# Two-layer graph network, one core: softmax statistics kept within a partition, head rows picked on TensorE, paired LayerNorm statistics

**Trace summary.** The page is one execution under the profiler, slowest core; times in us unless marked ns, Lnnn a source line. Parts: engine busy times, 40 slices in busy tenths (PEclk is TensorE's granted clock), DMA queues, the critical chain, the costliest instruction groups (busy, mean ns, idle before and its releaser), DMA issues. The chain is left out here.

```text
span 1607.1 us, 24168 instructions
## 1 busy us (share of the span) xinstructions
PE 872.6 (54%) x4875; PEld 622.1 (39%) x4875; DVE 1152.3 (72%) x4016; ACT 718.6 (45%) x1966; POOL 1147.4 (71%) x993
## 2 busy tenths in 40 slices
PE   0878777877778700000000066677677676777772
PEld 0656555655556500000000034444444444444441
DVE  3898898889888889888888655555556555665551
ACT  0788888888888921333333222222222222222220
POOL 5777777777777302777777648888888888888884
PEclk9999999999999955555555568888899888998887
DMA  8467777777777522555455313333333333333332
GB/s 273 133 206 217 231 211 222 216 226 209 221 224 222 177 85 72 163 161 157 149 161 161 121 48 47 51 49 52 49 51 51 49 49 49 50 49 49 49 41 23
DMA packets 177908, 201.94 MB, mean 126 GB/s; under 512 B 22201, under 2 KB 130876, under 8 KB 177743
## 3 DMA queue, kind: packets, MB, share of 16 engines
q1 hardware_dynamic: 119565, 122.87, 23.4%
q0 software_dynamic: 56496, 71.75, 22.7%
q10 hardware_dynamic: 1810, 6.93, 1.3%
HBM read 90.69 MB, written 109.84 MB: 125 GB/s over the span
## 5 line engine op out<-in xcount | busy, mean ns | idle before, releaser
L1061 POOL DMA_INDIRECT out_dram<-BD,sx x196 | 212.5, 1084 | 165.6 <-DVE BD L977 92.4
L1119 POOL DMA_INDIRECT XE<-out_dram,ixs x196 | 210.1, 1072 | 70.0 <-issue 54.4
L1232 DVE TENSOR_SCALAR XN<-bank,bwc 128x128 f32<-128x128 f32 x196 | 55.2, 344 | 238.7 <-PE bank L1364 238.7
L667 ACT ACTIVATE BD<-BD,nmr,rstd 128x128 f32<-128x128 f32 x392 | 171.4, 491 | 65.6 <-DVE nmr L556 65.6
L1133 POOL DMA_INDIRECT out_dram<-BS,sx x100 | 161.1, 1611 | 44.5 <-issue 39.1
L1133 POOL DMA_INDIRECT out_dram<-TS,sx x96 | 154.1, 1605 | 36.3 <-issue 26.9
L1027 PE MATMUL bank<-H,XN 128*128 128x128 f32 x2 | 0.8, 502 | 301.4 <-DVE BD L973 301.4
L725 PE MATMUL bank<-ident,BD 128*128 128x128 f32 x588 | 107.9, 295 | 77.0 <-DVE BD L549 74.8
L1345 PE MATMUL bank<-ident,XE 128*128 128x128 f32 x196 | 41.6, 349 | 181.8 <-DMA XE<-out_dram,ixs 181.8
L737 PE MATMUL bank<-wes,TS 128*128 128x132 f32 x392 | 100.8, 340 | 72.4 <-ACT TS L678 71.0
L1279 ACT ACTIVATE XN<-bank,b1c 128x512 f32<-128x512 f32 x49 | 33.7, 687 | 204.8 <-PE bank L1356 204.8
(11 more groups left out here) (222 smaller groups left out, 2935.7 us busy)
## 6 DMA issues: line engine op xcount, KB each, us to landing
out_dram<-BD SPq DMA_DIRECT2D x98, 512.0 KB, 3.0
base_rows<-BD SPq DMA_DIRECT2D x49, 256.0 KB, 3.7
BD<-base_rows SPq DMA_DIRECT2D x49, 256.0 KB, 3.2
H<-BD SPq DMA_DIRECT2D x49, 256.0 KB, 3.2
XE<-in_x_dram SPq DMA_DIRECT2D x13, 512.0 KB, 6.5
BD<-bond_rows SPq DMA_DIRECT2D x49, 128.0 KB, 2.1
bond_rows<-in_edge_attr_dram ACTq DMA_DIRECT2D x1, 6250.0 KB, 23.9
XN<-in_x_dram SPq DMA_DIRECT2D x12, 512.0 KB, 6.1
```

The source lines that it names most:

```text
L667: last = nc.scalar.activation(OT[u][:, g, w:w + D], OT[u][:, g, w + D:w + 2 * D], ACT.Relu, bias=nmr[:, slot, t:t + 1], scale=rstd[:, slot ...
L1061: pool.indirect_dma_start(out, bass.IndirectOffsetOnAxis(sx[:, u, c:c + 1], 0), RO4[u][:, c, :], None, bounds_check=lim, oob_is_err=False) ...
L1119: pool.indirect_dma_start(XS4[u][:, c, :], None, halves, bass.IndirectOffsetOnAxis(ixs[:, u, c:c + 1], 0), bounds_check=lim, oob_is_err=Fa ...
L1232: last = nc.vector.tensor_scalar(MS[:, c * D:(c + 1) * D], bM[:, c * D:(c + 1) * D], bwc[:, u % 2, c:c + 1], None, ALU.mult)
```

**Starting point.**

| | before |
|---|---|
| median of three runs | 1609.76 us |
| the profiled execution's own time | 1608.86 us |
| its span in the profile | 1607.1 us |
| mean granted TensorE clock, share of full speed | 0.818 |
| busy: PE / DVE / ACT / POOL | 872.6 / 1152.3 / 718.6 / 1147.4 us |
| last row addition of the first stage ends | 570.5 us |
| first work of the scatter stage | 622.4 us |
| first work of the message stage | 935.0 us |
| granted clock from 660 to 940 us, from 970 us to the end | 0.50, 0.87 |

**Computes.**

```python
h = jnp.maximum(_layernorm(x), 0.0)
h1 = (h @ W_embed).reshape(n, H, D)
z = dot_src[src] + dot_dst[dst]            # dots of h1 with a_src, a_dst per head
logit = jnp.where(z >= 0, z, NEG_SLOPE * z)
m = jax.ops.segment_max(logit, dst, num_segments=n)
e = jnp.exp(logit - m[dst])
prob = e / jax.ops.segment_sum(e, dst, num_segments=n)[dst]
out = jax.ops.segment_sum(h1[src] * prob[:, :, None], dst, num_segments=n)
x = x + out.reshape(n, H * D) + h @ W_lin + bias
h = jnp.maximum(_layernorm(x), 0.0)
...
msg = (jax.nn.relu(jnp.concatenate([h[src], h[dst], edge_attr]) @ W1 + b1) @ W2 + b2) * sigmoid(edge_attr @ Wa + ba)
x = x + h + jax.ops.segment_sum(msg, src, num_segments=n)
```

**Change tried.**

- The whole softmax stage goes, with its barrier. What stays of it (logits, maxima and sums within a partition, the exponentials) is put among the last row additions of the first stage. A segment's parts in different partitions keep their own maximum and sum.
- The reciprocal of the sums and the scaling of the weights are done four columns at a time, in the scatter loop.
- Weights that join the parts come from one combination over the maxima, in the fourth-last iteration; the head rows are joined with them and divided by the joined sum once the loop is through.
- Head rows and their base rows are picked by products with diagonal matrices on TensorE, eight per iteration, which ScalarE builds two iterations ahead, four per iteration. Head rows are no longer scattered to spare rows and loaded back.
- The statistics of two columns come from one instruction over interleaved columns, and the five small operations that joined half statistics go.
- The first loads of base rows, of bond rows and the first index copies are made before the barriers.

```diff
                 store(ITS - 1, (ITS - 1) % 4, 0)
+                for u in range(4):
+                    sp.wait_ge(st_b[u], 16 * (ITS // 4 + (u == 0)))
+                for n in range(4):
+                    load_base(sp, n, n)
                 store(ITS - 1, (ITS - 1) % 4, 1)
+                for u in range(4):
+                    for half in range(2):
+                        sp.wait_ge(st_o[u][half], 16 * (ITS // 4 + (u == 0)))
...
-                link(nc.vector.scalar_tensor_tensor(sidx[:, :], hend[:, :], hrow[:, 0:1], off, ALU.mult, ALU.add))
+                link(nc.vector.tensor_scalar(off, emask[:, :], -far, far, ALU.mult, ALU.add))
+                nc.vector.tensor_tensor(sidx[:, :], off, key0[:, :], ALU.add)
...
                 measure_rows(ITS - 1, u3, 3).then_inc(var_ready, 1)
                 scales(ITS + 1, u1, 16, LN)
                 add_rows(ITS - 3, u1, 1)
+                dve.wait_ge(ix_ready, ITS - 4)
+                nc.vector.tensor_scalar(gsrc, gsrc, 2.0, None, ALU.mult)
+                link(nc.vector.tensor_scalar(hend, nsame, -1.0, 1.0, ALU.mult, ALU.add))
+                nc.vector.tensor_tensor(hend[:, 0:COLS - 1], hend[:, 0:COLS - 1], hmask[:, 0:COLS - 1], ALU.mult)
+                nc.vector.tensor_tensor(hend[:, COLS - 1:COLS], hmask[:, COLS - 1:COLS], hashead[:, :], ALU.mult)
+                nc.vector.tensor_scalar(pen, same, -1.0, BIG, ALU.add, ALU.mult)
                 scales(ITS + 2, u2, 16, LN)
+                nc.vector.tensor_scalar(penn, nsame, -1.0, BIG, ALU.add, ALU.mult)
+
+                dve.wait_ge(h_taken, G4 * ITS)
+                rs4 = rsrc.unsqueeze(2).to_broadcast([P, COLS, HEADS])
+                link(nc.vector.tensor_tensor(Z[:, :, :], Z[:, :, :], rs4, ALU.mult))
+                link(nc.vector.tensor_tensor(Z[:, :, :], Z[:, :, :], ZD[:, :, :], ALU.add))
+                link(nc.vector.scalar_tensor_tensor(Z[:, :, :], Z[:, :, :], SLOPE, Z[:, :, :], ALU.mult, ALU.max))
                 add_rows(ITS - 2, u2, 0)
+                for h in range(HEADS):
+                    last = nc.vector.tensor_tensor_scan(F[:, :, h], pen, Z[:, :, h], -BIG, ALU.add, ALU.max)
+                link(last)
                 add_rows(ITS - 2, u2, 1)
+                for h in range(HEADS):
+                    last = nc.vector.tensor_tensor_scan(Q[:, ::-1, h], penn[:, ::-1], F[:, ::-1, h], -BIG, ALU.add, ALU.max)
+                link(last)
                 add_rows(ITS - 1, u3, 0)
+                for n in range(2):
+                    hs = slice(2 * n, 2 * n + 2)
+                    nc.vector.tensor_tensor(Z[:, :, hs], Z[:, :, hs], Q[:, :, hs], ALU.subtract).then_inc(s_shift, 1)
                 add_rows(ITS - 1, u3, 1)
+                for h in range(HEADS):
+                    dve.wait_ge(s_exp, 1 + h // 2)
+                    last = nc.vector.tensor_tensor_scan(F[:, :, h], same, Z[:, :, h], 0.0, ALU.mult, ALU.add)
+                link(last)
+                for h in range(HEADS):
+                    last = nc.vector.tensor_tensor_scan(S[:, ::-1, h], nsame[:, ::-1], F[:, ::-1, h], 0.0, ALU.mult, ALU.max)
...
+                nc.scalar.activation(std[:, 0, 0:1], epsc[:, :], ACT.Exp)
+                for n in range(2):
+                    hs = slice(2 * n, 2 * n + 2)
+                    act.wait_ge(s_shift, n + 1)
+                    nc.scalar.activation(Z[:, :, hs], Z[:, :, hs], ACT.Exp).then_inc(s_exp, 1)
...
-                        last = nc.vector.tensor_tensor(M[:, :, h], Q[:, :, h], free_, ALU.mult)
-                    link(last)
-                    for s, m in ((0, hmask[:, :]), (1, tmask)):
-                        for h in range(HEADS):
-                            last = nc.vector.scalar_tensor_tensor(M[:, :, h], m, tot[:, s, h:h + 1], M[:, :, h], ALU.mult, ALU.add)
-                        link(last)
-
-                combine(3, 2, (p_h, p_t), ALU.add, ALU.max)
-                nc.vector.tensor_tensor(Z[:, :, :], Z[:, :, :], M[:, :, :], ALU.subtract).then_inc(s_exp, 1)
...
-                combine(0, 3, (m_h, m_t), ALU.mult, ALU.add)
-                link(nc.vector.reciprocal(M[:, :, :], M[:, :, :]))
-                link(nc.vector.tensor_tensor(Z[:, :, :], Z[:, :, :], M[:, :, :], ALU.mult))
-                link(nc.vector.tensor_tensor(Z[:, :, :], Z[:, :, :], rs4, ALU.mult))
...
                 def body(it, u, k):
                     sp.wait_ge(sc_h1, it + 1)
+                    sp.wait_ge(sc_picked, it + 1)
                     sp.sem_inc(sc_lgo, 1)
                     if upto(it, ITS - 2):
                         sp.wait_ge(sc_x1, it + 2)
                     else:
-                        sp.wait_ge(sc_carry, 1)
+                        sp.wait_ge(sc_tailw, 1)
                     sp.dma_start(H3[:, bass.ds(it * G4, G4), 0:D], RO4[u][:, :, 0:D]).then_inc(st_h[u], 16)
                     if upto(it, ITS - 5):
-                        load(it + 4, u)
+                        load_base(sp, it + 4, u)
+                loop4(sp, body)
+                sp.wait_ge(bond_rows, 16)
+                sp.wait_ge(bond_tail, 16)
                 for n in range(4):
...
+                    load_bonds(sp, n, n)
...
                 def body(it, u, k):
-                    n = [0]
                     before = past(k) or u
...
+                    base = PRE + STEPS * it + extra[0]
+                    more = upto(it, ITS - 2)
+
+                    def need(n):
+                        dve.wait_ge(sc_chain, base + n)
                     par, prev = u % 2, 1 - u % 2
-                    hv = H3[:, bass.ds(it * G4, G4), 0:D]
-                    pv = Z[:, bass.ds(it * G4, G4), :].unsqueeze(3).to_broadcast([P, G4, HEADS, HD])
+                    at = bass.ds(it * G4, G4)
+                    hv = H3[:, at, 0:D]
+                    pv = Z[:, at, :].unsqueeze(3).to_broadcast([P, G4, HEADS, HD])
                     h3 = hv.rearrange("p c (h d) -> p c h d", d=HD)
-                    v = mark(nc.vector.tensor_tensor(h3, h3, pv, ALU.mult))
+                    after = bass.ds(it * G4 + G4, G4)
+
+                    def step(c):
+                        j = it * G4 + c
+                        left_of = col(j if isinstance(it, int) and j == 0 else j - 1)
+                        mark(nc.vector.scalar_tensor_tensor(H[:, col(j)], H[:, left_of], same[:, bass.ds(j, 1)], H[:, col(j)],
+                                                            ALU.mult, ALU.add))
+                    need(0)
+                    mark(nc.vector.tensor_tensor(h3, h3, pv, ALU.mult))
                     if before:
                         dve.wait_ge(sc_std, it)
...
+                        mark(nc.vector.reciprocal(rstd[:, prev, 0:G4], std[:, prev, 0:G4]))
+                    else:
+                        mark(nc.vector.memset(rstd[:, prev, 0:G4], 0.0))
+                    need(2)
+                    step(0)
+                    if before:
+                        mark(nc.vector.tensor_tensor(rstd[:, prev, 0:G4], rstd[:, prev, 0:G4], emask[:, bass.ds(it * G4 - G4, G4)],
+                                                     ALU.mult))
+                    else:
+                        mark(nc.vector.memset(nmr[:, prev, 0:G4], 0.0))
+                    if more:
+                        mark(nc.vector.reciprocal(rec[:, par, :, :], S[:, after, :]))
+                    else:
+                        mark(nc.vector.memset(rec[:, par, :, :], 0.0))
+                    need(5)
+                    step(1)
+                    if before:
+                        nc.vector.scalar_tensor_tensor(nmr[:, prev, 0:G4], mean_of(prev)[:, 0:G4], -1.0, rstd[:, prev, 0:G4],
+                                                       ALU.mult, ALU.mult).then_inc(sc_norm, 1)
+                    if more:
+                        mark(nc.vector.tensor_tensor(rec[:, 2 + par, :, :], rec[:, par, :, :],
+                                                     rsrc[:, after].unsqueeze(2).to_broadcast([P, G4, HEADS]), ALU.mult))
+                    else:
+                        mark(nc.vector.memset(rec[:, 2 + par, :, :], 0.0))
+                    need(7)
+                    step(2)
+                    if more:
+                        mark(nc.vector.tensor_tensor(Z[:, after, :], Z[:, after, :], rec[:, 2 + par, :, :], ALU.mult))
+                    else:
+                        mark(nc.vector.memset(rec[:, par, :, :], 0.0))
+                    need(9)
+                    step(3)
                     if past(k):
                         dve.wait_ge(sc_done[u], 16 * G4 * k)
                         dve.wait_ge(st_h[u], 16 * k)
                     dve.wait_ge(ld_b[u], 16 * (k + 1))
-                    need(v)
+                    need(10)
                     nc.vector.tensor_tensor(RO4[u][:, :, D:W], hv, BS4[u], ALU.add).then_inc(sc_x1, 1)
                     if before:
                         dve.wait_ge(sc_h1, it)
                         last4 = RO4[(u + 3) % 4]
```

(132 more changed lines are left out.)

219 lines of the change are left out of this document (59 added, 160 removed).

**Estimate beforehand.** The prediction took one-engine-at-a-time work, mostly VectorE's, before the scatter stage and GpSimd's 5.85 us per iteration in the scatter loop as bounds. Sum: 1609.8 - 40.5 - 6.3 + 2 - 2 = 1563 us, range 1552 to 1577.

**Effect.** The kernel now needs 4.0% less time.

| | before | after |
|---|---|---|
| median | 1609.82 us (8 runs) | 1545.54 us (8 runs) |
| ratio, 95% interval | | 0.9598, 0.9583 to 0.9614 |
| the profiled execution's own time / its span | 1608.86 / 1607.1 us | 1550.7 / 1549.0 us |
| mean granted TensorE clock | 0.818 | 0.869 |
| last product of the first stage taken to first weighing of the scatter stage | 60.2 us | 22.6 us |

The kernel became 64.3 us faster, 17.5 us more than forecast. The stretches of the two profiles tell where: 37.6 us came from the softmax work, 20.6 us from the scatter loop, 6.3 us from its end. The message stage, untouched but for its first loads, gave nothing.

A forecast was written before the change was run, and what follows sets the result against it.

The forecast's parts named there:

- the scatter loop gives nothing: Scatter loop: GpSimd's scatters and the gaps between them set 5.85 us per iteration, so the change gains nothing there.
- the chain of VectorE and ScalarE after the change: Scatter loop: with fewer small operations and four added scalings it needs about 5.5 us per iteration, below GpSimd's 5.85.
- The softmax term: Between first stage and scatter stage: of 51.8 us run one engine at a time, some 11 remain; minus 40.5 us.
- The head-row term: End of scatter loop: the head rows' scatter follows the last one directly instead of 6.6 us later; minus 6.3 us.
- The price of the join weights: Scatter loop, once: about 7 us of VectorE and two table loads cost about 2 us, GpSimd having work in hand.
- TensorE's products and ScalarE's diagonal matrices would fit beside the rest: Scatter loop, per iteration: eight products, about 4.2 us at half clock, and four scalings, about 1.65 us, fit within 5.85 us.
- The 2 us hoped for from a busy TensorE ahead of the message stage: Start of message stage: TensorE being busy before it may spare its first, half-clock products; minus 2 us.
- The strongest way to the other side: Scatter loop: scalings delay every row addition by 1.65 us, 81 us over 49 iterations, to about 1644 us; slower: 0.03.

**Why the prediction was right or wrong.**

The time was forecast at 1563 us with a range of 1552 to 1577; it came to 1545.5. The direction was right, the size too small: the forecast gain was 46.8 us, the measured one 64.3. The missing term is the scatter loop, put at nothing where it gave 20.6 us.

The step that failed was "the scatter loop gives nothing". It took GpSimd's 1.084 us per scatter and 0.38 us between them as GpSimd's own pace, 5.85 us per iteration, because the profile names nothing that GpSimd waited for. But the 0.38 us were a mean of 0.30 within a set and 0.63 in front of one, and the set began 0.80 or 0.81 us after VectorE's row addition in nearly every iteration of the loop. VectorE's chain of dependent instructions was the pace: its row additions were 5.83 us apart, 6.23 in every fourth iteration. The prediction put the chain of VectorE and ScalarE after the change at about 5.5 us (5.29 measured) and held it against GpSimd's 5.85, but never worked it out for the kernel before. The main cause of the unforeseen gain is the paired statistics: they shorten that chain from the first statistics instruction to the next weighing from 1.68 us (2.07 in every fourth iteration) to 0.67, against about 0.5 us that the new reciprocals and products put back. Added to the kernel before alone, they took it from 1612.5 to 1589.0 us; with the old statistics put back into the changed kernel it took 1599.0 us instead of 1545.5. Taking away a quarter of the scatters from the kernel before left its row additions 5.8 to 6.2 us apart (one run). In the change the loop went from 284.7 to 264.1 us, the join included; with the paired statistics alone it went to 260.1, so beyond the statistics the change took nothing off the loop, and the 4 us between the two are about the price of the join.

The softmax term, forecast at 40.5 us, measured 37.6 us and is the largest part of the gain. The mechanism was right: the stage was one serial chain on VectorE, and leaving both combinations and the wide reciprocal out of the kernel before shortened it by 27.2 us, which is the sum of their durations. The forecast left some 11 us of the stage (its own figures, 13 us less 3 us in gaps, give 10). The sum was 2.9 us too large, because it left out a wait: VectorE is now through 4.3 us before the next stage can start. What it waits for is the last store, as far as the traces show. SyncE, which waits for that store to land, is the last engine at the barrier, 6.1 us after it issued the store, and in the changed kernel with the old statistics the same store landed 6.2 us after its issue. The change issues four loads of base rows in front of that store, which went out 1.5 us after its rows were ready. A variant without these early loads was not run.

The head-row term, 6.3 us, was right to the tenth: the head scatter starts 1.3 us after the start of the last other one, not 7.6.

The price of the join weights, forecast at 2 us because GpSimd would have work in hand, was 4.3 us. VectorE's row additions are 11.8 us apart there in place of 4.9, 7 us more, and GpSimd trailed VectorE by only 3.7 us, of which 0.8 are the shortest distance seen.

That TensorE's products and ScalarE's diagonal matrices would fit beside the rest was right. The four matrices take 1.28 us where 1.65 were forecast, and at a granted clock of 0.50 the eight products take 3.8 us where 4.2 were. ScalarE still idles 0.57 us after the matrices before the normalisation factors come, and with a quarter of both the kernel took the same share of the time before, 0.9600 against 0.9598.

The 2 us hoped for from a busy TensorE ahead of the message stage did not come. The windows of the kernel after, behind the last products (856 to 874 us) and at the message stage's start (874 to 890 us), show it: busy us of PE, PEld, DVE, ACT and POOL, then the granted clock, the DMA share and GB/s.
```profile
856.00:874.00 18.00, 0.97 (x3) 0.67 (x4) 0.94 (x4) 0.70 (x3) 6.11 (x7) 0.50 0.24 78
874.00:890.00 16.00, 10.99 (x26) 5.00 (x27) 11.98 (x45) 3.79 (x7) 12.30 (x12) 0.50 0.17 51
```
TensorE has almost nothing to do for 18 us ahead of the message stage, its granted clock is 0.50 there (the 1.2 GHz level), and it stays so through the first 16 us, where the kernel before had a mean of 0.61.

The strongest way to the other side, each row addition delayed by the diagonal matrices for 81 us in all, did not happen for the same reason: they fill time in which ScalarE waited for VectorE anyway.

Added up, 37.6, 20.6 and 6.3 us make 64.5 us, against 64.3 between the medians. That this agrees so closely is in part luck: the profiled execution of the kernel after is 5 us above its median, and against the kernel before it has 3.6 us more in the first stage and 3.3 us more in the message stage. Both lie in the spread of the profiles. Up to the last product taken, kernels with an unchanged first stage took 562.1 to 566.4 us, and the changed one with a quarter of the products 562.2 against 565.7. In the message stage three variants of the kernel before took 674.3 to 674.7 us and two of the changed kernel 674.8 to 677.2, so no price of the change was found in it beyond that spread.

**What to carry to other kernels.**

A pause that the profile calls "issue" can still be a wait: compare the pause before the first instruction of a set with the pauses within it, and look whether the set starts at a fixed short distance after the instruction that feeds it. Both signs are needed: before the change the distance was 0.81 us with a pause of 0.63 in place of 0.30, and after it the distance was just as fixed, at 2.45 us, without a longer pause and without a wait. Where both are there, the feeding engine's chain is the pace, and removing small dependent instructions from that chain pays until the fed engine's own pace is reached: with the paired statistics alone VectorE's iteration fell to 4.80 us, and GpSimd's 5.3 then held the loop. Work given to an engine that idles inside the loop was free here; work in a stage of its own behind a barrier had cost its whole length.

**What the runs showed of the hardware that was not expected.**

The same VectorE iteration is slower inside the hardware loop than unrolled. In the kernel after, the row additions of the unrolled iterations are 4.84 us apart and those of the loop 5.29; before, 5.27 against 5.83, with 6.23 in every fourth. In the loop most steps that depend on the step before them start 0.18 us after it, in the unrolled part about 0.04. Why was not tested.

A scatter takes 0.98 us on GpSimd where VectorE is idle, as at the end of the scatter stage, and 0.98 to 1.49 us where VectorE works beside it. In the kernel before, a row addition (L977) ran during 41 of the 52 scatters over 1.2 us, but during only 6 of the 110 below 1.0 us; while VectorE was in the loop of the kernel after, no scatter took over 1.09 us.

The Trainium skill, page "SBUF — State Buffer", section "SBUF: two separate sides", says that a GpSimd instruction and a VectorE instruction exclude each other on a shared pair of ports when VectorE's is in a two-port mode or reads two SBUF operands, in the second case only where GpSimd's instruction reads SBUF. The traces agree in part: scatters are short where VectorE is idle, and the row addition reads two SBUF operands. But an accumulation step (L956), which reads two as well, ran during 50 of the 110 short ones. Which instruction holds a scatter up was not isolated.

Behind the head scatter the stage ends late. Its data land 2.5 us after its issue at 862.95 us, yet the message stage starts at 873.6 us, 10.6 us after the issue. It is the same in the kernel before (924.35 to 934.98 us), and only 6.5 us when it runs with three scatters per iteration in place of four. What takes the 8 us behind the landing is open.
